# Softmax denominators repeated in spare value columns and normalised on the engines, rough scores in two row groups, and new orders, in a gated cross-attention block with routed experts

## The diff under test

**Denominators.** The ones fill all 16 spare value columns instead of one, so a unit's product holds each denominator on 16 rows, opposite the values. ScalarE now takes each bank twice, scaled by a mask per partition (`side`, 1 on the even or on the odd 16 rows of each 32): once for the values' rows, once for the denominators'. The even unit goes to `pv`, the odd one to `pv_more`. GpSimd adds the two for the denominators (`pair_sums`) and for the values (`pair_values`). Now all 128 rows of one tile are values and all rows of the other are denominators, but those of the odd unit stand where the even unit's values are. VectorE turns the denominators in 32x32 blocks, takes the reciprocal of one column of each 16, in swapped order, and turns them back, reading each 16 times (`recip`); `norm` multiplies as before. The nine transfers of a pair and their DRAM tensor are gone.

**Rough scores.** The weights' order puts four heads of a group on rows 0 to 63 and four on rows 64 to 127 (`HB` = 4). `kblock` holds four heads in width instead of eight, and each rough piece uses 64 rows. Neighbouring pieces n = 2i, 2i+1 use the two row groups. Of three such pairs, two hold three heads of one tile of queries, and one holds the fourth head of two tiles (two matmuls). There are still 192 pieces and 192 reductions. Stacking queries and keys takes twelve transfers each, half the size.

**Orders.** All step lists and banks are new. The small loads and both halves of the first batch's x are issued ahead of the weights; the maxima's transfer of half 0 is issued ahead of the second half's queries. Up to the first score there are 42 rough pieces in TensorE's list (31 before). Between the last `weigh_rest` and the last expert pair of group 0 there are nine expert pairs (ten before). `place` of group 0 stands behind maximum 155 in VectorE's list (167 before). In GpSimd's list the additions of pairs 0 to 9 stand ahead of the first gather, those of pairs 10 to 15 between gathers and scatters of group 0. The list of the last group is as before.

```diff
     "small_load": (0,),
-    "x_load": (8, 9, 18, 20, 22, 25, 32, 44),
+    "x_load": (1, 2, 12, 14, 21, 22, 25, 29),
-    "kstack_load": (14, 19, 47, 73),
+    "kstack_load": (15, 26, 30, 39),
-    "qstack_load": (21, 23, 33, 46, 58, 82, 94, 107),
-    "max_load": (24, 30, 39, 51, 65, 89, 98, 112),
+    "qstack_load": (20, 24, 28, 32, 36, 40, 44, 48),
+    "max_load": (23, 27, 31, 35, 41, 45, 49, 50),
...
+        def rough_piece(n):
+            b, hf, c, i, a = n // 48, n % 48 // 24, n % 12 // 6, n % 6 // 2, n % 2
+            t = TH * hf + 2 * (n % 24 // 12)
+            jobs = [(0, t + i, 0, 3)] if i < 2 else [(0, t, 3, 4), (1, t + 1, 3, 4)]
+            return b, hf, c, slice(64 * a, 64 * a + 64), jobs
...
-                        sp.dma_start(qstack[i:MROW:NP, :, part(hf)],
-                                     qp[q][:, :, part(hf if q == 0 else 0)]).then_inc(qstack_in, 16)
+                        for a in range(2):
+                            sp.dma_start(qstack[i:MROW:NP, a * HPC:(a + 1) * HPC, part(hf)],
+                                         qp[q][a * 64:(a + 1) * 64, :, part(hf if q == 0 else 0)]).then_inc(qstack_in, 16)
...
-                    pe.matmul(F[:, 0:(hi - lo) * KV], qp[0][:, c, t * P:(t + 1) * P], kblock[:, c, lo:hi, :],
-                              start=True, stop=True).then_inc(made["rough"], 1)
+                    for at, t, lo, hi in jobs:
+                        mm = pe.matmul(F[:, at * KV:(at + hi - lo) * KV], qp[0][rows, c, t * P:(t + 1) * P],
+                                       kblock[rows, c, lo:hi, :], start=True, stop=True)
+                    mm.then_inc(made["rough"], 1)
...
-                    act.copy(pv[:, u % 2, par, :], F[:, :]).then_inc(pv_out, 1)
+                    if par == 1 and u >= 1:
+                        act.wait_ge(sums_done, u)
+                        act.wait_ge(values_done, u)
+                    to = pv_more if par else pv[:, u % 2]
+                    act.mul(to[:, 0, :], F[:, :], side[:, 1 - par:2 - par])
+                    act.mul(to[:, 1, :], F[:, :], side[:, par:par + 1]).then_inc(pv_out, 1)
...
-                    dve.reciprocal(rec_pack[:, :], den_pack[:, u % 2, :]).then_inc(rec_done, 1)
+                        dve.wait_ge(attn_done, u)
+                    dve.wait_ge(sums_done, u + 1)
+                    dve.transpose(rec[:, :], pv[:, u % 2, 0, :]).then_inc(turned, 1)
+                    dve.wait_ge(turned, 2 * u + 1)
+                    dve.reciprocal(rec_one[:, :, :], rec[:, :].rearrange("p (k s r) -> p k s r", s=2, r=16)[:, :, ::-1, 0]
+                                   ).then_inc(turned, 1)
+                    dve.wait_ge(turned, 2 * u + 2)
+                    dve.transpose(rec[:, :].rearrange("p (k s r) -> p k s r", s=2, r=16),
+                                  rec_one[:, :, :].unsqueeze(3).broadcast_to([P, 16, 2, 16])).then_inc(rec_done, 1)
...
-                    dve.tensor_tensor(attnT[:, pr, part(hf)], pv[:, u % 2, 0, :], rec_row[:, :], ALU.mult
+                    dve.tensor_tensor(attnT[:, pr, part(hf)], pv[:, u % 2, 1, :], rec[:, :], ALU.mult
...
+                    pool.wait_ge(pv_out, 2 * u + 2)
+                    pool.tensor_tensor(pv[:, u % 2, 0, :], pv[:, u % 2, 0, :], pv_more[:, 0, :], ALU.add
+                                       ).then_inc(sums_done, 1)
...
+                    pool.wait_ge(pv_out, 2 * u + 2)
+                    pool.tensor_tensor(pv[:, u % 2, 1, :], pv[:, u % 2, 1, :], pv_more[:, 1, :], ALU.add
+                                       ).then_inc(values_done, 1)
```

More of the change, by code:

```diff
@@ L12 @@
 AX_X = mybir.AxisListType.X
+AX_XY = mybir.AxisListType.XY
 EPS = 1e-5
 PE_STEPS = {
-    "w_turn": (0, 1, 2),
-    "rw_turn": (3,),
-    "wo_turn": (4,),
-    "ctx_turn": (5, 12, 17, 199),
-    "ew_turn": (6, 7, 8, 10, 14, 19, 20, 21),
-    "keys": (9, 15, 101, 207),
-    "values": (11, 13, 197, 297),
-    "x_turn": (16, 18, 22, 23, 38, 39, 85, 88, 108, 109, 162, 165, 224, 225, 305, 306),
-    "query": (24, 25, 32, 37, 54, 60, 100, 134, 173, 222, 292, 303, 350, 357, 400, 418),
-    "rough": (26, 27, 28, 29, 30, 31, 33, 34, 35, 36, 40, 41, 42, 43, 44, 45, 46, 47, 48, 49, 50, 51, 52, 53, 55, 56,
[8 rows of a table removed]
@@ new lines @@
+    "keys": (8, 27, 127, 239),
+    "values": (11, 21, 191, 303),
+    "query": (12, 18, 41, 49, 73, 79, 103, 117, 172, 175, 225, 228, 296, 297, 360, 366),
+    "rough": (14, 15, 16, 17, 19, 20, 22, 23, 24, 25, 28, 29, 31, 32, 34, 35, 37, 38, 39, 40, 42, 43, 44, 45, 51, 52,
[8 rows of a table added]
+    "ew_turn": (26, 30, 33, 46, 57, 60, 63, 66),
+    "max_turn": (50, 107, 169, 227, 298, 354, 414, 459),
+    "score": (76, 77, 78, 80, 81, 82, 85, 86, 87, 89, 90, 91, 96, 97, 98, 104, 105, 106, 110, 111, 122, 123, 124,
[7 rows of a table added]
+    "weigh": (88, 92, 112, 118, 138, 146, 166, 183, 205, 224, 245, 247, 255, 267, 285, 290, 337, 339, 346, 377, 383,
+        400, 424, 425, 448, 464, 468, 482, 494, 498, 509, 510),
@@ L56 @@
         559, 561, 563, 565),
-    "expert": (480, 503, 513, 514, 516, 519, 525, 527, 532, 535, 539, 540, 544, 547, 549, 550, 552, 554, 556, 558,
+    "expert": (441, 472, 489, 513, 518, 523, 526, 527, 533, 536, 538, 541, 544, 546, 549, 550, 552, 554, 556, 558,
         560, 562, 564, 566),
@@ L150 @@
[L150 to L151 removed]
+    "small_load": (0,),
+    "x_load": (1, 2, 12, 14, 21, 22, 25, 29),
+    "weight_load": (3, 4, 5, 6),
+    "ctx_load": (7, 10, 17, 18),
+    "bias_load": (8,),
+    "expert_load": (9, 19),
+    "residual_load": (11, 13, 34, 38, 43, 47, 52, 54),
+    "kstack_load": (15, 26, 30, 39),
+    "bias_rows": (16,),
+    "qstack_load": (20, 24, 28, 32, 36, 40, 44, 48),
@@ L172, in gated_block @@
 def gated_block(nc, x, ctx, g_xattn, g_ffn, w_q, w_k, w_v, w_o, router_w, router_b, expert_w, expert_b, out,
-                rows, rec_room):
+                rows):
     B, S, D = x.shape
@@ L295, in gated_block @@
         pv = sb("pv", [P, 2, 2, HALF])
-        den_pack = sb("den_pack", [P, 2, 32])
-        rec_pack = sb("rec_pack", [P, 32])
-        rec_row = sb("rec_row", [P, HALF])
+        pv_more = sb("pv_more", [P, 2, HALF])
+        rec = sb("rec", [P, HALF])
+        rec_one = sb("rec_one", [P, 16, 2])
+        side = sb("side", [P, 2])
         attnT = sb("attnT", [P, 2, S])
@@ L375, in gated_block @@
         pv_out = sem("pv_out")
-        den_in = [sem(f"den_in{i}") for i in range(4)]
-        merged = [sem(f"merged{i}") for i in range(2)]
+        side_done = sem("side_done")
+        sums_done = sem("sums_done")
+        turned = sem("turned")
+        values_done = sem("values_done")
         rec_done = sem("rec_done")
-        rec_stored = sem("rec_stored")
-        rec_in = sem("rec_in")
         attn_done = sem("attn_done")
```

257 lines of the change are left out of this document (112 added, 145 removed), and 59 rows, old and new, of tables (ACT_STEPS, DVE_STEPS, PE_STEPS).

## The program it belongs to

```python
x = x + tanh(g_xattn) * xattn(layernorm(x), ctx)      # x (4,1024,256), ctx (4,154,256)
x = x + tanh(g_ffn) * ffn(layernorm(x))

def xattn(query, kv):                                  # 16 heads of 16, T_kv = 154
    q, k, v = query @ w_q.T, kv @ w_k.T, kv @ w_v.T
    attn = softmax(einsum('bqhd,bkhd->bhqk', q, k) / 4)
    return einsum('bhqk,bkhd->bqhd', attn, v) @ w_o.T

def ffn(x):                                            # 8 experts, the best one per token
    probs = softmax(x @ router_w.T + router_b)
    y = x @ expert_w[argmax(probs)].T + expert_b[argmax(probs)]
    return y * max(probs)
```

## The kernel as it stood

| | |
|---|---|
| median of three runs | 447.51 us (447.26 to 452.32) |
| profiled execution | 453.49 us, span of its instructions 451.8 us |
| mean granted TensorE clock | 0.873 |
| busy TensorE / VectorE / ScalarE / GpSimd | 345.0 / 269.9 / 173.5 / 156.7 us |
| bytes moved by the hardware queue | 42.11 MB in 42492 packets |

### One profiled run, no edit

How to read it: one execution, slowest core, us unless ns; L and a number is a source line. 1 busy time by engine, 2 the same in 40 slices (tenths; PEclk the granted TensorE clock), 3 DMA queues, 4 the chain that set the end, 5 groups by cost and what they waited for, 6 DMA issues and landing times.

```text
span 451.8 us, 6881 instructions
## 1 busy us (share of the span) xinstructions
PE 345.0 (76%) x1966; PEld 183.0 (41%) x1966; DVE 269.9 (60%) x739; ACT 173.5 (38%) x380; POOL 156.7 (35%) x178
## 2 busy tenths in 40 slices
PE   2968739997989869979897987598957573976861
PEld 2754213331344335525334324145745352744540
DVE  3586976997897955858998984422735641211110
ACT  2363216455667536663654652274302000111100
POOL 8722022302031100111201104432566737676671
PEclk9998987996999989998999996699968955868665
DMA  5845870281291636578185274636445602323220
GB/s 144 282 142 137 186 141 1 62 211 39 79 195 42 136 70 163 135 195 204 47 165 121 74 157 118 175 86 174 119 128 172 187 35 65 115 74 121 85 86 16
DMA packets 48415, 55.17 MB, mean 122 GB/s; under 512 B 10740, under 2 KB 38134, under 8 KB 48380
## 3 DMA queue, kind: packets, MB, share of 16 engines
q1 hardware_dynamic: 42492, 42.11, 37.9%
q0 software_dynamic: 5888, 12.62, 9.7%
HBM read 28.46 MB, written 14.70 MB: 96 GB/s over the span
## 4 chain that ended last, share of the span: by engine, by line
DMA 33%; PE 21%; SPq 16%; issue 12%; DVE 10%; POOL 4%; ACT 3%; POOLq 0%; DVEq 0%; ACTq 0%
SPq L483 8%; DMA out<-xs,ids 7%; PE bank L786 7%; DMA xs<-token_rows,ids 6%; DMA den_pack<-pv 5%; DMA rec_row<-rec_rows 3%; DMA rec_rows<-rec_pack 3%; DMA qstack<-qp 3%; SPq L475 2%; SPq L507 2%; DMA xs<-in_L_ffn_expert_w 2%; PE bank L710 2%; PE bank L686 2%; PE bank L669 2%; POOL xs L1273 2%
## 5 line engine op out<-in xcount | busy, mean ns | idle before, releaser
L831 ACT ACTIVATE probs<-bank 128x512 f32<-128x512 f32 x160 | 86.4, 603 | 52.5 <-PE bank L669 34.7
L1010 DVE TENSOR_REDUCE mx<-bank 128x3 f32<-128x462 f32 (+1 forms) x192 | 97.6, 574 | 7.8 <-PE bank L646 7.7
L786 PE MATMUL bank<-ewT,xsT 128*128 x184 | 61.8, 474 | 12.9 <-ACT xsT L938 12.6
L1178 DVE SCALAR_TENSOR_TENSOR xs<-bank,xs 128x256 f32<-128x256 f32 x46 | 20.1, 478 | 75.8 <-PE bank L788 75.8
L1273 POOL DMA_INDIRECT xs<-token_rows,ids x46 | 47.3, 1029 | 49.3 <-DVE ids L1169 21.1
L1282 POOL DMA_INDIRECT out<-xs,ids x46 | 47.3, 1029 | 38.8 <-DVE xs L1178 27.6
L646 PE MATMUL bank<-kblock,qp 128*128 128x462 bf16 (+1 forms) x192 | 53.4, 354 | 7.2 <-DVE mx L1010 6.1
L669 PE MATMUL bank<-qstack,kstack 97*128 97x512 bf16 x128 | 44.2, 409 | 16.4 <-DMA qstack<-nmT 7.1
L938 ACT COPY xsT<-bank 128x512 f32<-128x512 f32 (+1 forms) x24 | 13.6, 573 | 101.7 <-PE bank L773 99.6
L786 PEld LDWEIGHTS bank<-ewT,xsT 128*128 128x128 f32 x184 | 39.4, 237 | 27.2 <-issue 20.8
L1254 POOL TENSOR_TENSOR qp<-rq,qp 128x512 bf16<-128x512 f32 x16 | 18.4, 1157 | 68.8 <-ACT qp L898 68.8
(11 more groups left out here) (150 smaller groups left out, 441.1 us busy)
## 6 DMA issues: line engine op xcount, KB each, us to landing
qstack<-qp SPq DMA_DIRECT2D x48, 256.0 KB, 5.2
token_rows<-shared_b SPq DMA_DIRECT2D x8, 1026.0 KB, 7.5
xn<-in_x SPq DMA_DIRECT2D x8, 512.0 KB, 5.8
shared_b<-in_x SPq DMA_DIRECT2D x8, 512.0 KB, 5.5
rec_row<-rec_rows SPq DMA_DIRECT2D x16, 256.0 KB
xs<-in_L_ffn_expert_w SPq DMA_DIRECT2D x2, 1024.0 KB, 7.0
pv<-pv SPq DMA_DIRECT2D x64, 32.0 KB, 2.0
kstack<-kp SPq DMA_DIRECT2D x24, 80.0 KB, 2.8
```

Source lines behind the costliest of these rows:

```text
L786: pe.matmul(F[:, q * D:(q + 1) * D], xsT[:, j % 2, q, kc * P:(kc + 1) * P], ewT[:, bass.ds(e, 1), kc, :], start=kc == 0, stop=False)
L831: act.activation(probs[:, g % 2, k, :], F[:, :], ACT.Exp, scale=SCALE).then_inc(probs_done, 1)
L1010: dve.tensor_reduce(mx[:, t, :].rearrange("p (h c) -> p h c", c=C)[:, lo:hi, c], F[:, 0:(hi - lo) * KV].rearrange("p (h k) -> p h k", k=KV ...
```

## A guess before measuring

In attention TensorE's load was taken as the first limit (87% busy), VectorE as the fuller engine afterwards. An earlier attention end (-22.4 us) and the experts behind it (-3) made -25.4, from 447.5 to 422; range 404 to 443.

## On the chip

The edit saved 3.9% of the run time.

The changed kernel took 432.26 us (median of 4 runs, 430.12 to 433.8), the kernel before 449.81 beside it: a ratio of 0.961, 95% interval 0.952 to 0.969. On another chip the pair stood at 436.65 and 455.45, 0.958 (0.953 to 0.963). The profiled execution has a span of 432.0 us, where the one of before has 451.8.

What follows compares the result with a forecast made beforehand.

Steps and rivals of the forecast that it cites:

- Rough pieces: TensorE in attention: row halves overlap, rough pieces fall from 33.8 to 15.8 us, a gain of 18; engine 217 to 200.
- Turns: VectorE's two 32x32 turns per pair: 0.69 us each, between bounds of 0.55 and 1.31.
- GpSimd's additions: 32 additions at 1.157 us, 37 us on GpSimd, called hidden; holding VectorE for 3 us, 6 at most.
- VectorE's sum: VectorE's busy time between first score and last product with the values: from 183.6 to 204.5 us.
- Transfers: SyncE's queue: 144 issues go, 72 half-size ones come; a query batch takes 7.8 us to issue for 4.28, hidden in attention.
- Start: Up to the first score: x at about 7 us, first maximum near 25, first score at 60 instead of 68.
- Attention: First score to last product with the values: VectorE fuller, 204.5 / 0.87 = 235 us, ending at 295 instead of 317.4.
- Behind it: After attention: nine expert pairs of group 0 instead of ten, less 2.3 us of additions: -3 us; last 81 us unchanged.
- Rival B: Denser attention without DRAM round trips: fuller engine at 91%, 225 us of attention, -38 in all, 409 us; chance 0.17.
- Rival C: TensorE's row halves don't overlap, or drains at mode changes eat the gain: 443 us, same time; chance 0.14.
- D: VectorE becomes the new bound, turns at 1.31 us add 19 us: 444 us, same time; chance 0.08.
- E: Slower: turns far dearer than a multiply, from 1.7 us each; at 2.34 us the time is 479; chance 0.09.

Runs made afterwards that it cites:

- a_turns2: The changed kernel with each of VectorE's two 32x32 turns done twice; 455.06 us, ratio 1.008 to the kernel before.
- a_noadd: The changed kernel without GpSimd's two additions per pair and with a mask of all ones, output not the block's; 428.44 us, ratio 0.940 to the kernel before.
- b_split: The kernel before with only its query and key transfers each cut in two, twelve issues for six, same bytes; 489.9 us, ratio 1.073 to the kernel before.
- a_split4: The changed kernel with each query and key transfer cut once more in two, 24 issues per stack; 526.04 us, ratio 1.176 to the kernel before.

## Looking back

### Why the prediction came out as it did

The time lay in the range and on the side that had the largest chance. The likeliest value was 422, a span of 426; the span came to 432.0. Of the 25.4 us forecast 19.8 came: the start gave 6.1 for 8, attention 10.5 for 14.4, the rest 3.2 for 3. Step by step:

- **Rough pieces.** Halves overlap, as forecast: 28.2 us alone against 45.2, 17 less where 18 were forecast. The two levels were both forecast some 12 us too low (15.8 and 33.8): the price of 0.21 came from two-head pieces, and a pair of three-head ones takes 0.37, so the difference is right by luck. But TensorE in the stretch fell to 214.75, not to 200. This is the term that missed most. I took the pieces' own time from the engine's busy time, and the two don't subtract: added line by line, TensorE's groups of the stretch make 248.3 us before and 237.9 after, more than the engine's 217.0 and 214.75, since the ends of matmuls overlap their neighbours. So 17 us fewer in the rough rows left only 2.3 in the engine: 8.1 of it had lain under other matmuls, and the rows of the other lines grew by 6.6 (query products 2.0, turns of the residual's tiles 2.1, expert products 3.2 more). In the changed kernel the engine is 90% busy, fuller than VectorE.
- **Turns.** 0.703 and 0.711 us for 0.69. Right; a second set is paid at 0.9 of its length in a_turns2.
- **ScalarE.** Its busy time grew by 16.9 us for 17, and it is 64% busy; that this is hidden no run tests. The scaled copy took 0.69 to 0.71 us where half of the plain pair would be 0.54.
- **GpSimd's additions.** 1.33 and 1.28 us for 1.157. "Hidden there" was the wrong word: their work is hidden, their hold on VectorE was put at 3 us, 6 at most, and a_noadd shows 8, past that bound.
- **VectorE's sum.** 206.6 for 204.5. The sum held, with contention too small in it and other terms too large (the key block, 1.00 us for 1.16, is one).
- **Transfers.** "In attention the queries come early, so this hides" is true of the changed kernel alone (waits of 5.2 us). I had put no price on the case in which it is not, and cuts of another kind cost more than anything else here: 34 us in b_split and 92 in a_split4. It was no rival, and should have been one, on the slower side.
- **Start.** x came at 8.4 for 7, the first maximum at 30.2 for 25, the first score at 62.0 for 60. The 5 us to the maximum are GpSimd's memsets, in part (25.7 without them), which I had not put beside VectorE's list. By transfers the score was forecast for 57; the queries' issues began 4.5 us later than their 42, at 46.45, and the maxima went out at 55.6 for 51. The 60 that I took lay 3 us above that chain, and this allowance, not the reasoning, kept the miss at 2 us.
- **Attention.** 238.9 for 235: VectorE's share of 87% was right (86.5%), its load 2 us more. But the rule was that the fuller engine is busy 87%, and the fuller one is TensorE: 214.75 / 0.87 would be 247. It ran at 90%, and the two misses nearly cancel, which is luck. The last product ends at 300.8 for 295.
- **Behind it.** -2.7 for -3, and the tail 0.5 shorter. Right.

Rival B, denser attention, fell: VectorE's share is 86.5%, where 91% would have been needed. Rival C gave the right warning for another reason: TensorE stayed near its old load, although its halves overlap; that the pieces drain the array at a change of mode is not shown by any row. D and E fell with the turn at 0.71.

What the change is made of, by ratios to before: the row groups alone 1.044; with the normalisation on the engines too 1.036, which their intervals do not part; with the new orders 0.958 to 0.961. So the new orders are worth 7.5% to the two edits, and without them the edits lose. Which engine's order does it stays open: the orders wait on each other, and one exchanged alone would stand still. The new normalisation with the old rough pieces was not tried either, as the wide key block leaves too little SBUF for its tiles.

### What to carry to other kernels

Count the issues of a queue per stage, and follow who waits for the last of them to land: cutting a transfer in two costs nothing in bytes, and one way of cutting cost 34 us here where another left the copy behind it no later. When two engines stand at 85 to 90%, price what is put on one of them at nearly its full length, and price with it what a third engine's work does to the duration of theirs. Busy times of a line do not subtract from those of an engine where instructions overlap, so take the gain from an experiment or from a bound. Compare small steps only beside each other: one kernel's ratio moved by 2.6% from one chip to another.

### What was not expected of the hardware

- An issue on SyncE's queue does not get cheaper with size: six of 256 KB took 4.28 us (0.71 each), twelve of 128 KB 7.83 (0.65), twenty-four of 64 KB 17.5 to 18.5 (0.73 to 0.77).
- Beside GpSimd's memsets of the start a VectorE operation on 128x4 took 1.95 us, where 0.17 is usual, and four normalisations of 128x256 3.99 where they take 1.54 otherwise.
- The maxima, which VectorE reads from PSUM, took 577 ns both with and without GpSimd's additions. The multiply and the turns kept their times too; stretched were normalisations and operations on 128x4 in SBUF.
- Two neighbouring matmuls of 64 rows by 462 columns took 0.37 us on different halves of the rows and 0.56 on the same half.
- Twelve transfers of 128 KB into the query stack let the copy behind them go 1.9 us after the last issue where each filled sixteen rows of the stack, and 5.2 us after it where each filled eight.
